# Graph attention: the attention products of two graphs next to each other in every second round, with the output projection one round later

**Profiler page.** How to read it: one execution, slowest core, us unless ns; L and a number is a source line. 1 busy time by engine, 2 the same in 40 slices (tenths; PEclk the granted TensorE clock), 3 DMA queues, 4 the chain that set the end, 5 groups by cost and what they waited for, 6 DMA issues and landing times.

```text
span 1240.4 us, 34374 instructions
## 1 busy us (share of the span) xinstructions
PE 1219.7 (98%) x11796; PEld 1058.5 (85%) x11796; DVE 1054.1 (85%) x5094; ACT 1025.2 (83%) x4007; POOL 868.0 (70%) x775
## 2 busy tenths in 40 slices
PE   8999999999999999999999999999999999999996
PEld 7888888888888888888888888888888888888885
DVE  5788888888888888888888888888888888888986
ACT  6888888888888888888888888888888888888874
POOL 1777777677677777777776777677777777777774
PEclk9999999999999999999999999999999999999999
DMA  6022211222121222112221212221122212122100
GB/s 234 22 72 86 78 56 54 81 77 80 56 76 64 72 86 80 54 54 81 77 80 62 79 55 71 87 80 54 59 83 71 80 62 78 55 72 87 54 27 27
DMA packets 58895, 88.85 MB, mean 72 GB/s; under 512 B 3680, under 2 KB 54624, under 8 KB 58720
## 3 DMA queue, kind: packets, MB, share of 16 engines
q1 hardware_dynamic: 58720, 86.65, 21.5%
HBM read 61.47 MB, written 25.17 MB: 70 GB/s over the span
## 4 chain that ended last, share of the span: by engine, by line
PE 95%; DVE 2%; ACT 1%; POOL 1%; issue 1%; DMA 0%; POOLq 0%; SPq 0%; DVEq 0%
PE turn_bank L208 21%; PE turn_bank L210 21%; PE turn_bank L209 21%; PE pT_bank L256 14%; PE score_bank L244 9%; PE turn_bank L268 8%; ACT probs L496 1%; DVE neg_a L623 0%; DVE out_sb L687 0%; DMA xT_raw<-xT_dram 0%; POOL inv_std L778 0%; POOL probs L771 0%; ACT pT L503 0%; DVE xT_lo L598 0%; DVE neg_sum L635 0%
## 5 line engine op out<-in xcount | busy, mean ns | idle before, releaser
L496 ACT ACTIVATE probs<-neg_a,neg_max 128x128 f32<-128x128 f32 x1536 | 596.5, 396 | 4.3 <-DVE neg_max L623 3.5
L771 POOL TENSOR_TENSOR probs<-probs,row_scale 128x768 f32<-128x768 f32 x256 | 376.9, 1472 | 199.8 <-DVE row_scale L651 199.8
L764 POOL TENSOR_TENSOR fold<-neg_a 128x384 f32<-128x384 f32 x256 | 283.3, 1107 | 118.0 <-DVE neg_max L623 117.9
L623 DVE CUSTOM_DVE_ANT_0 neg_a<-score_bank,adj_sb 128x128 f32<-128x128 f32 x1536 | 333.2, 285 | 0.1
L503 ACT ACTIVATE pT<-pT_bank 128x384 f32<-128x384 f32 x512 | 220.8, 484 | 103.7 <-PE pT_bank L256 103.5
L496 ACT ACTIVATION_READ_ACCUMULATOR probs<-neg_a,neg_max 128x1 f32 x1536 | 299.8, 195 | 0.0
L208 PE MATMUL turn_bank<-xT_hi,w_hi 128*128 128x512 f32 (+1 forms) x594 | 241.0, 406 | 1.7 <-DVE w_lo L605 1.7
L210 PE MATMUL turn_bank<-xT_hi,w_lo 128*128 128x512 f32 (+1 forms) x594 | 231.8, 390 | 0.0
L209 PE MATMUL turn_bank<-xT_lo,w_hi 128*128 128x512 f32 (+1 forms) x594 | 230.6, 388 | 0.0
L256 PE MATMUL pT_bank<-ident,probs 128*128 128x128 f32 x1536 | 217.1, 278 | 0.3 <-ACT pT L503 0.3
L256 PEld LDWEIGHTS pT_bank<-ident,probs 128*128 128x128 f32 x1536 | 173.9, 141 | 20.9 <-issue 1.1
(11 more groups left out here) (39 smaller groups left out, 1949.4 us busy)
## 6 DMA issues: line engine op xcount, KB each, us to landing
xT_raw<-xT_dram SPq DMA_DIRECT2D x32, 768.0 KB, 4.6
x_sb<-x_dram SPq DMA_DIRECT2D x32, 768.0 KB, 4.7
out_dram<-out_sb SPq DMA_DIRECT2D x128, 192.0 KB, 1.9
adj_sb<-adj_dram SPq DMA_DIRECT2D x32, 256.0 KB, 3.1
w_raw<-wq_t_dram SPq DMA_DIRECT2D x1, 576.0 KB, 5.6
w_raw<-wk_t_dram SPq DMA_DIRECT2D x1, 576.0 KB, 6.7
w_raw<-wv_t_dram SPq DMA_DIRECT2D x1, 576.0 KB, 7.7
w_raw<-wo_t_dram SPq DMA_DIRECT2D x1, 576.0 KB, 8.4
```

Of the source, the lines that this page charges most:

```text
L496: last = nc.scalar.activation(probs[t % 2][:, u, :], neg_a[t % 2][:, u, :], ACT.Exp, bias=neg_max[t % 2][:, u:u + 1], scale=-1.0, accum_ou ...
L623: last = nc.vector.tensor_tensor_reduce(out=neg_a[t % 2][:, u, :], in0=score_bank[trio][:, c * N:(c + 1) * N], in1=adj_sb[q % 2][:, b, :], ...
L764: nc.gpsimd.tensor_tensor(fold[:, u, :], neg_a[t % 2][:, u, 0:N // 2], neg_a[t % 2][:, u, N // 2:N], ALU.add).then_inc(fold_done, 1)
L771: nc.gpsimd.tensor_tensor(probs[t % 2][:, u, :], probs[t % 2][:, u, :], row_scale[:, u].unsqueeze(2).broadcast_to([P, HALF, N]), ALU.mult) ...
```

**Old kernel.**

- median of 3 runs: 1242.7 us (1242.09 to 1244.19)
- the profiled execution, its time: 1242.15 us
- its span, first to last instruction: 1240.4 us
- PE busy: 1219.7 us, 98%
- DVE busy: 1054.1 us, 85%
- ACT busy: 1025.2 us, 83%
- POOL busy: 868.0 us, 70%
- mean granted TensorE clock: 0.998 of full speed
- data moved: 88.85 MB, mean 72 GB/s

**Task.**

```python
q = (x @ Wq.T).reshape(N, 12, 32)
k = (x @ Wk.T).reshape(N, 12, 32)
v = (x @ Wv.T + bv).reshape(N, 12, 32)
a = einsum('nhd,mhd->hnm', q, k) * 384 ** -0.5 + adj
a = where(all(a == 0, -1)[..., None], -inf, a)
a = nan_to_num(softmax(a, -1))
o = einsum('hnm,mhd->nhd', a, v).reshape(N, 384)
y = x + o @ Wo.T + bo
out = (y - mean(y)) / sqrt(var(y) + 1e-5)
```

**Change tried.** Rounds alternate. In a round of an even graph t, PE does attend(t-1) and right behind it attend(t); in the round of an odd graph it does none. attend(t) of an even graph no longer writes a turn bank. It writes the unused columns 384 to 511 of score banks 0, 1 and 2, which are now one tensor with four banks. project_out(t-1) takes the place that project_out(t) had, in every round, and so the residual, the statistics, the normalisation and the store of a graph come a round later. Turn bank 0 holds the attention result of odd graphs, the output projection of all graphs and one of the query or key blocks (3 or 0) of an odd round; turn bank 1 the other blocks.

With that come these waits and places:

- `pT` is there twice, since pT of an odd graph is read a round later.
- PE waits in attend(t) for even t until DVE has done the bias of graph t+1, and before scores(t+3) until `keep_oT_lo`(t) is done (`oT_lo_done`), since that reads the score banks.
- ACT does `keep_oT_hi`(t-1) at the head of an even round, and `keep_oT_hi`(t) between the last transposed copies and the last trio of exponentials. Both wait for the output projection before (`y_psum`); the second one also waits until the bias of graph t+2 is done.
- DVE does `keep_oT_lo`(t-1) at the head of an even round, and `keep_oT_lo`(t) behind the statistics of graph t-1 and ahead of the second value block. In odd rounds there is none.
- Query block 4 or 1 goes to turn bank 1 and waits for the second value block (`v_done`).
- SP loads `xT` at graph 2 of a quad, ahead of the store, where it was at graph 3.
- From graph 118 on the order is as before: `last_graphs` does attend(117) and attend(118) in its first round, and project_out(118) as an extra block at the end of that round; from then on each graph has its own attend and its project_out in its round. DVE and POOL have the residual to normalise of graphs 117 and of 118 in that round.

The diff, cut to its core (renamings of banks, the tail's bank numbers and lines that only follow from these left out):

```diff
+TAIL_BANK = (1, 0, 0, 1)
+def home(t):
+    return 0 if t <= TAIL else TAIL_BANK[t % QUAD]
+def in_spare(t):
+    return t <= TAIL and t % 2 == 0
...
-        pT = sb("pT", [P, HEADS, N])
+        pT = [sb(f"pT{p}", [P, HEADS, N]) for p in range(2)]
-        score_bank = [bank(f"score_bank{i}") for i in range(ROWS)]
+        score_bank = ctx.enter_context(nc.psum_tensor("score_bank", [P, ROWS, 512], f32))
+        spare = score_bank[:, 0:CHUNKS, HIDDEN:512]
...
-                    if b == 3 and q + 3 < QUADS:
+                    if b == 2 and q + 3 < QUADS:
                         sp.wait_ge(xT_lo_done, CHUNKS * (q + 3))
                         load_xT(q + 3)
...
             def attend(t):
                 pe.wait_ge(v_done, t + 1)
                 pe.wait_ge(pT_done, 4 * t + 4)
+                if in_spare(t):
+                    pe.wait_ge(neg_a_done, 4 * (t + 2))
...
+                        if in_spare(t):
+                            dst = score_bank[part, c, HIDDEN:512]
+                        else:
+                            dst = turn_bank[home(t)][part, c * N:(c + 1) * N]
...
             def first_half(q):
-                wait_y_read(t - 1)
+                if q > 0:
+                    wait_y_read(t - 2)
+                    attend(t - 1)
                 attend(t)
                 scores(t + 2)
                 transpose_probs(t + 1, 0)
                 pe.wait_ge(qk_done, kn + 3)
                 project_v(t + 2, 1)
-                project_out(t)
+                if q > 0:
+                    project_out(t - 1)
                 transpose_probs(t + 1, 1)
                 pe.wait_ge(v_done, t + 3)
                 project_v(t + 3, 1)
 
-                wait_y_read(t)
+                wait_y_read(t - 1)
                 project_qk(q + 1, 3, 0)
-                pe.wait_ge(v_done, t + 4)
-                attend(t + 1)
+                pe.wait_ge(oT_lo_done, t + 1)
                 scores(t + 3)
                 transpose_probs(t + 2, 0)
+                pe.wait_ge(v_done, t + 4)
+                project_qk(q + 1, 4, 1)
                 pe.wait_ge(qk_done, kn + 4)
-                project_qk(q + 1, 4, 0)
-                project_out(t + 1)
+                project_out(t)
                 transpose_probs(t + 2, 1)
                 pe.wait_ge(qk_done, kn + 5)
-                project_qk(q + 1, 5, 0)
+                project_qk(q + 1, 5, 1)
...
             def last_graphs():
-                wait_y_read(t - 1)
+                wait_y_read(t - 2)
+                attend(t - 1)
                 attend(t)
...
-                project_out(t)
+                project_out(t - 1)
                 transpose_probs(t + 1, 1)
                 pe.wait_ge(v_done, t + 3)
-                project_v(t + 3, 0)
+                project_v(t + 3, 1)
+                wait_y_read(t - 1)
+                project_out(t)
...
             def keep_oT_hi(t):
                 act.wait_ge(oT_psum, t + 1)
+                act.wait_ge(y_psum, t)
+                if in_spare(t):
+                    act.wait_ge(neg_a_done, 4 * (t + 3))
...
         @block.scalar
...
             def graph(t):
+                if t > TAIL:
+                    keep_oT_hi(t)
+                elif t > 0 and t % 2 == 0:
+                    keep_oT_hi(t - 1)
...
-                keep_oT_hi(t)
...
                 if more:
                     keep_pT(t + 1, 2)
                     keep_pT(t + 1, 3)
+                if in_spare(t):
+                    keep_oT_hi(t)
                 if more2:
                     exp_trio(t + 2, 3)
...
         @block.vector
...
             def graph(t):
-                if not bias_first:
-                    keep_oT_lo(t)
+                g = t if t > TAIL else t - 1
+                if g >= 0 and not in_spare(g) and not bias_first:
+                    keep_oT_lo(g)
...
-                residual(t)
-                statistics(t)
-                mean_variance(t)
-                add_eps(t)
+                if g >= 0:
+                    residual(g)
+                    statistics(g)
+                    mean_variance(g)
+                    add_eps(g)
                 if b == 1 and has_after:
                     keep_xT_lo(q + 2, 1)
+                if in_spare(t):
+                    keep_oT_lo(t)
                 if b % 2 == 0 and t <= TAIL:
                     keep_v(t + 3, turn)
-                normalise(t)
+                if g >= 0:
+                    normalise(g)
                 if more2:
                     mask_half(t + 2, 1)
+                if t == TAIL:
+                    residual(t)
...
+                    normalise(t)
...
         @block.gpsimd
...
             def graph(t):
+                g = t if t > TAIL else t - 1
...
-                inverse_std(t)
-                if t + 1 < BATCH:
-                    add_bo(t + 1)
+                if g >= 0:
+                    inverse_std(g)
+                    if g + 1 < BATCH:
+                        add_bo(g + 1)
...
+                if t == TAIL:
+                    inverse_std(t)
+                    add_bo(t + 1)
```

More of the change, by code:

```diff
@@ L243, in scores @@
                         row = slice(HEAD * r, HEAD * (r + 1))
-                        last = nc.tensor.matmul(score_bank[r][:, c * N:(c + 1) * N], qkT[p][row, c, tok],
+                        last = nc.tensor.matmul(score_bank[:, r, c * N:(c + 1) * N], qkT[p][row, c, tok],
                                                 qkT[p][row, CHUNKS + c, tok], start=True, stop=True)
@@ L264, in attend @@
                 pe.wait_ge(pT_done, 4 * t + 4)
+                if in_spare(t):
+                    pe.wait_ge(neg_a_done, 4 * (t + 2))
                 for c in range(CHUNKS):
                     for r in range(ROWS):
[L267 to L270, removed]
+                        h, part = ROWS * c + r, slice(HEAD * r, HEAD * (r + 1))
+                        if in_spare(t):
+                            dst = score_bank[part, c, HIDDEN:512]
+                        else:
+                            dst = turn_bank[home(t)][part, c * N:(c + 1) * N]
+                        last = nc.tensor.matmul(dst, v_sb[p][:, b, HEAD * h:HEAD * (h + 1)],
+                                                pT[t % 2][:, CHUNKS * r + c, :], start=True, stop=True)
                 last.then_inc(oT_psum, 1)
@@ L318, in second_half @@
                 transpose_probs(t + 3, 0)
-                project_v(t + 4, 0)
-                project_out(t + 2)
+                project_v(t + 4, 1)
+                project_out(t + 1)
                 transpose_probs(t + 3, 1)
                 pe.wait_ge(v_done, t + 5)
-                project_v(t + 5, 0)
+                project_v(t + 5, 1)
                 pe.wait_ge(xT_lo_done, CHUNKS * (q + 3))
[L326 to L329, removed]
+                wait_y_read(t + 1)
+                project_qk(q + 2, 0, 0)
+                pe.wait_ge(oT_lo_done, t + 3)
                 scores(t + 5)
                 transpose_probs(t + 4, 0)
+                pe.wait_ge(v_done, t + 6)
+                project_qk(q + 2, 1, 1)
                 pe.wait_ge(qk_done, ka + 1)
-                project_qk(q + 2, 1, 1)
-                project_out(t + 3)
+                project_out(t + 2)
                 transpose_probs(t + 4, 1)
@@ L623, in bias_trio @@
                     last = nc.vector.tensor_tensor_reduce(
-                        out=neg_a[t % 2][:, u, :], in0=score_bank[trio][:, c * N:(c + 1) * N],
+                        out=neg_a[t % 2][:, u, :], in0=score_bank[:, trio, c * N:(c + 1) * N],
                         in1=adj_sb[q % 2][:, b, :], scale=-1.0, scalar=BIG, op0=ALU.add, op1=ALU.min,
@@ L659, in keep_oT_lo @@
                 dve.wait_ge(oT_hi_done, t + 1)
-                nc.vector.tensor_tensor(oT_lo[:, :, :],
-                                        turn_bank[ATTEND_BANK[t % QUAD]][:, 0:HIDDEN]
-                                        .rearrange("p (c n) -> p c n", c=CHUNKS),
-                                        oT_hi[:, :, :].bitcast(f32), ALU.subtract).then_inc(oT_lo_done, 1)
+                src = spare if in_spare(t) else turn_bank[home(t)][:, 0:HIDDEN].rearrange("p (c n) -> p c n", c=CHUNKS)
+                nc.vector.tensor_tensor(oT_lo[:, :, :], src, oT_hi[:, :, :].bitcast(f32), ALU.subtract)\
+                    .then_inc(oT_lo_done, 1)
             def residual(t):
```

66 lines of the change are left out of this document (34 added, 32 removed).

**Outcome.** The kernel now needs 0.63% less time.

The changed kernel took 1234.91 us (median of four executions, 1234.57 to 1235.68) against 1242.51 for the kernel before beside it: ratio 0.9937, 95% interval 0.9925 to 0.9948. So it is 7.6 us faster; the forecast was 1234.8. The profiled execution took 1235.19 us, its span is 1233.4. A second set of the same kernel on another occasion had 1234.73 to 1237.39 in four executions (a fifth, with a mean granted clock of 0.61, is left out). Where two such executions part is shown at the end.

A forecast was written before the change was run, and what follows sets the result against it. PE was taken to set each round's pace, with one small DVE wait per quad. 7.7 + 2.6 - 1.0 - 1.4 = 7.9 us off the profiled 1242.15 gave 1234.25; median 0.55 higher, 1234.8 us; range 1230.8 to 1241.5.

The forecast's parts named there:

- Pairs: Even graphs 2 to 118 attend beside the odd graph: 0.79 - 0.66 = 0.13 us a pair, 59 pairs, 7.7 us gained.
- the cadence: At the joint of two attends, the second continues at 0.11 us a group, 0.66 for six groups.
- the upper bound: Second attend's cost if the joint takes 0.22 us, like the step to a next stage: 0.11 more paid.
- the other case: Rival: attends do not run on, joint costs 0.22 instead of 0.11, 6.5 us lost, 1241.3 us; chance 0.08.
- The small wait: Second even round of a quad: PE's 0.09 us wait for DVE's first value copy goes, 29 times, 2.6 us gained.
- The wait before the odd scores: scores(t+3) newly waits for `oT_lo`(t), done at 7.7 against scores at 9.14: 1.4 us of cover, no cost on PE.
- DVE just in time: End of even round: DVE's last mask step ends at 10.0, odd round's first bias can start at 10.1 after the scores.
- Start-up: Graph 0's round: second value block could come 1.56 us earlier but waits for the first's copy; about 1.0 us lost.
- Tail: Round of graph 118: extra 3.4 us DVE chain, 2.2 covered by PE's pieces; 1.4 us lost in all, bounds 0 and 4.7.
- the tail's upper bound: Tail loses 4.7 us (3.4 + 1.3); sign: some 3 us wait before graph 120's attend, granted clock below 1 behind it.
- the value taken for the clock: Tail: a longer PE wait can lower its clock, worth 0.37 x 3.5 = 1.3 us, counted in the upper bound.

The follow-up runs named there:

- The run with scores in between: Changed kernel with scores(t+2) between attend(t) and attend(t-1) on PE in 58 even rounds: 1243.17 us, ratio 1.0001 to the kernel before.
- The runs in the kernel before: Kernel before with DVE's value copy ahead of `xT_lo`: ratio 1.0089; between third and fourth bias trio: 1.0012; with `xT_lo` step on 64 of 512 columns: 0.9974.
- the run with the tail's new order: Changed kernel with normalise of graph 118 moved behind the bias steps of round 119: 1233.32 us, ratio 0.9925 to the kernel before.

**Why the prediction was right, and where it was not.**

**Pairs: 7.7 forecast, 7.5 measured.** Two rounds fell from 18.867 to 18.740 us where no wait of DVE stood, and 59 times 0.127 is 7.5. The choice of the cadence over the upper bound, for which no row of the trace before spoke directly, was the one that carried the forecast. The run with scores in between shows the price of the other case.

**The small wait: 2.6 forecast, 2.8 measured** (from the scores of graph 4 to those of graph 120 the loop takes 10.2 less, of which 58 pairs make 7.4). DVE and PE in the second even round of the changed kernel:

```profile
622.13 0.55 DVE L642 TENSOR_TENSOR v_sb<-turn_bank,bv_sb 128x384 f32<-128x384 f32 x1
...
623.21 0.42 PE L219 MATMUL turn_bank<-w_hi,xT_hi 128*128 128x384 f32 x1
```

The copy ends 0.53 ahead of the block; 0.6 was forecast. The reason given was right but too narrow. It counted one wait on one list. The runs in the kernel before showed a second one behind it, the residual, with hardly more to spare; the change takes both away, since it puts all of PE's blocks later in the round.

**The wait before the odd scores: 1.4 us of cover forecast, 1.64 measured**, and nothing lost there. Most of the difference is a slip: the prediction's own terms, 6.55, 0.43 and 0.56, add up to 7.54 and not to 7.7, and `oT_lo` ended 7.50 behind the scores. **DVE just in time: wrong, 0.85 and 0.32 idle in the two halves of the quad instead of 0.1.** Two terms of that sum failed. The normalisation started 7.9 behind the scores and not 8.2, through the slip and because the value copy takes 0.47 from start to start, not 0.55. And its duration was taken as 0.88 from the earlier trace rows. In the half shown it took 0.52, where it starts 0.72 after POOL's add (606.33 to 607.35) has started; in the other half it took 0.97. In 127 of 128 rounds, before and after, it starts inside that add and ends 0.22 behind it, so it is the shorter the later it starts: 0.87 to 1.17 before, 0.51 to 1.17 after. The other end of the round, the scores, came as forecast at 9.14 behind the ones before.

**Start-up: 1.0 forecast, 0.94 measured.** DVE's copy and PE's block in the round of graph 0:

```profile
41.64 0.55 DVE L642 TENSOR_TENSOR v_sb<-turn_bank,bv_sb 128x384 f32<-128x384 f32 x1
...
42.25 0.44 PE L219 MATMUL turn_bank<-w_hi,xT_hi 128*128 128x384 f32 x1 [0.58 <-DVE v_sb L642]
```

The copy ended at 42.19; 42.1 was worked out. Graph 0's attend also began 0.23 later than in the trace of before. Half of this is the profiled execution, whose first scores already stand 0.11 later. The other half belongs to the change and was not forecast: in seven traces with the change this attend starts 0.25 to 0.26 behind ACT's last copy of `pT`, in four without it 0.14 to 0.15. What makes the difference was not tried.

**Tail: 1.4 forecast, 2.2 measured.** The timeline of the changed kernel: DVE at the head of the round of graph 119, and PE's waits in the rounds of graphs 118, 120 and 121:

```profile
1154.55 1.17 DVE L716 TENSOR_SCALAR out_sb<-y_sb,mean_var,inv_std 128x384 f32<-128x384 f32 x1 [0.66 <-POOL inv_std L818]
1155.64 0.55 DVE L691 TENSOR_TENSOR oT_lo<-turn_bank,oT_hi 128x384 fp32r<-128x384 f32 x1
1156.11 0.28 DVE L653 CUSTOM_DVE_ANT_0 neg_a<-score_bank,adj_sb 128x128 f32<-128x128 f32 x1
...
1150.34 0.41 PE L219 MATMUL turn_bank<-w_hi,oT_hi 128*128 128x384 f32 x1 [0.60 <-DVE oT_lo L691]
1161.79 0.86 PE L285 MATMUL turn_bank<-pT,v_sb 128*32 128x128 f32 x24 [2.77 <-ACT pT L527]
1172.53 0.86 PE L285 MATMUL turn_bank<-pT,v_sb 128*32 128x128 f32 x24 [0.69 <-ACT qkT L512]
```

Two windows of the same stretch (length, busy PE, PEld, DVE, ACT, POOL, granted clock, DMA, GB/s), and last, from PE's timeline of the kernel before, a wait in the round of graph 121 that the earlier trace rows don't have:

```profile
1159.02:1161.79 2.77, 0.00 (x0) 0.03 (x1) 2.20 (x8) 2.77 (x12) 2.46 (x3) 1.00 0.00 0
1163.60:1165.50 1.90, 1.90 (x12) 1.84 (x9) 1.87 (x14) 0.75 (x2) 1.26 (x1) 0.50 0.59 137
```

```profile
1179.28 0.86 PE L268 MATMUL turn_bank<-pT,v_sb 128*32 128x128 f32 x24 [1.04 <-ACT qkT L488]
```

The chain is as named in the prediction: the extra normalisation, 0.66 of waiting for POOL's `inv_std` ahead of it, then oT_lo and the bias steps of graph 121, and ACT's exponentials and copies behind them. PE then waits 2.77. This is the sign that the prediction named for the tail's upper bound, a wait of some 3 us ahead of the attend of graph 120 and a lower clock behind it. The clock was granted in full through the wait, and in the window from 1163.60, behind the attend, it was 0.50, the lower of its two levels. The sum: waits of PE are 0.60, 2.77 and 0.69, 4.06 in all, against 0.96, 1.30 and 1.04, 3.30, before: 0.76 more. From the attend of 120 to that of 121 are 10.74, without the wait 10.05; in the run with the tail's new order it is 9.82 and 8.62. So the clock cost 1.43. The step of the prediction that was mis-sized is the value taken for the clock. It was known from the earlier trace rows as 1.3, and it was put into the upper bound; the forecast of 1.4 had 1.2 of waiting, of which 0.76 came, and 0.2 for the rest, where the clock took 1.43. With the normalisation behind the bias (PE's timeline and a window of that run):

```profile
1160.21 0.86 PE L285 MATMUL turn_bank<-pT,v_sb 128*32 128x128 f32 x24 [1.02 <-ACT pT L527]
```

```profile
1162.10:1164.00 1.90, 1.90 (x15) 1.90 (x14) 1.87 (x12) 0.88 (x2) 1.04 (x1) 1.00 0.54 122
```

The wait is 1.02 instead of 2.77, the clock stays at full speed, and the span is 2.5 shorter (1230.9), within the 1.7 to 2.7 expected. 0.51 of the wait comes back ahead of the attend of graph 121 (1.20 instead of 0.69). The median is 3.4 below that of the changed kernel in the set beside it, and 1.6 below that of the first set.

**The sum.** 7.5 + 2.8 - 0.9 - 2.2 - 0.2 (the later start) = 7.0, which is the difference of the two spans (1240.4 and 1233.4). The forecast against the profiled execution, 7.9, was 0.9 too much: 0.8 for the tail, 0.2 for the later start and 0.2 for the pairs, less what the small wait and the start-up gave more. That the median met the forecast to 0.1 us is partly chance: sets of this kernel differ by 1.8.

**What to carry to other kernels.**

Two like stages side by side save the change between stages, here 0.13 us each time, and this is found by reading a trace from start to start, not from busy shares. A wait on a list that another engine works off in order is worth its length only if what stands behind it on that list has slack too: shorten the list, or come later, rather than move one item up. Where a longer wait of TensorE can drop its clock, put that price into the forecast itself and not only into its range.

**What the runs showed of the hardware.**

Steps of DVE and POOL on SBUF hold each other up, and the order of their starts decides which of them is late: `xT_lo` takes 0.69 or 1.25 us, the fold 1.01 or 1.40, a mask step of six columns 0.17 or 0.40. The normalisation takes 0.48 in the one round in which it starts outside POOL's add, and up to 1.17 inside it. A reordering on DVE by half a microsecond thus cost 11.9 us in all.

Part of the scatter between executions has a place. After the last wait of PE, of 1.74 to 1.75 us in both, the nine matmuls of the last output projection ran at the upper level of the clock in one execution and mostly at the lower one in another. First the changed kernel, then the run with two more steps on DVE, which has the same tail (PE's timeline, and a window of 3 us, for each):

```profile
1226.38 0.44 PE L219 MATMUL turn_bank<-w_hi,oT_hi 128*128 128x384 f32 x1 [1.74 <-DVE oT_lo L691]
```

```profile
1227.40:1230.40 3.00, 0.81 (x5) 0.49 (x3) 1.45 (x4) 0.00 (x0) 0.44 (x1) 1.00 0.00 0
```

```profile
1227.17 0.69 PE L222 MATMUL turn_bank<-w_hi,oT_hi 128*128 128x384 f32 x1 [1.75 <-DVE oT_lo L694]
```

```profile
1227.40:1230.40 3.00, 3.00 (x9) 2.50 (x9) 0.00 (x0) 0.00 (x0) 0.00 (x0) 0.52 0.17 66
```

From its first to its last matmul the projection took 1.49 us in the one and 2.72 in the other, and the spans are 1233.4 and 1235.6 with equal loops. Of the difference 1.4 lies behind this wait, and 0.8 between it and the wait of 2.64 one graph earlier. In eleven traces, of kernels with and without the change, the last projection took 1.49 to 1.51 in six and 2.39 to 2.73 in five. What decides between the two was not tried.
